# A mixture-of-experts tile's rows gathered whole by four indirect transfers instead of by quarters in sixteen, and spread afterwards by SyncE inside SBUF

## The chip, the cores and the metric

The kernel runs on one core of a Trainium2 chip. The metric is the device time of one execution in microseconds (us). The engines are called PE (TensorE; PEld is its weight load), DVE (VectorE), ACT (ScalarE), POOL (GpSimd) and SP (SyncE). POOL and SP issue DMA transfers. The numbers of the profile come from one execution under the hardware profiler; the timed runs are other executions, without it.

## The reference

The input is 4096 tokens of 512 numbers (4 batches of 1024). Two layers are computed, each with a residual:

```
x = x + attn(layernorm(x))     # linear attention, 16 heads: (elu(q)+1), (elu(k)+1), no softmax over keys
x = x + moe(layernorm(x))      # 8 experts, 2 of them for each token
moe: gates = softmax(x @ gating_w); the 2 largest gates, normalised to sum 1, choose the experts
     an expert takes its first 1280 tokens (capacity); the others are dropped
     h   = relu(rows @ w1[e] + b1[e])         # 512 -> 2048
     out = h @ w2[e] + b2[e]                  # 2048 -> 512
     each token receives the sum of its experts' outputs, weighted by the gates
```

All arrays are float32. The kernel multiplies each float32 matrix as two parts, a rounded high part and the rest (`_hi`, `_lo`), in three matmuls per product (lines 1665, 1668 and 1669).

## The kernel before, in words

**Two stages.** The first stage (about the first 450 us of the profile) is normalisation, attention and routing, in unrolled code. Routing leaves a table in device memory, `slot_table`: for each expert a list of slots, each with a token's number and its gate. The second stage is a loop over the 8 experts. An expert's tokens are worked off in up to three tiles of at most 512 tokens (BT = 4 blocks of 128). Tiles are numbered g, and the program counts how many each expert has at run time (`tiles_of`, L338). In this run 19 tiles go through the loop, after a first one in unrolled code.

**A tile.** PE computes the hidden layer in MC = 16 steps (`first_layer`, L1701); two steps later (LAG = 2) it adds each step's share of the second layer (`second_layer` and its parts, L1720 to L1759). ACT applies the bias and relu (`relu`, L867) and DVE splits the result into high and low part (`hidden`, L1154). A tile has 512, 384 or 320 columns in the first layer. During an expert's last tile, SP loads the next expert's weights in 8 pieces of w1 and 8 of w2 (`load_w1` L506, `load_w2` L513), paced by PE's progress (semaphores `h_full`, `mm2_done`); ACT and DVE split them at fixed steps of the tile (W1_AT: piece j at step 2j + 4; W2_AT: piece j at step 2j + 7) in the same instruction streams as the relus.

**The next tile's rows.** While tile g is computed, POOL runs `tile` (L795). `load_table` (L622) fetches the next tile's list of tokens: as `tab_g`, one slot to a partition, and as `tab_q`, the token numbers once more, laid out by quarters, in eight small transfers (L635, L639). `add_previous` (L693) adds the finished outputs of tile g-1 into the result with four indirect accumulating transfers. `gather_next` (L654) multiplies the numbers by 4 and adds the quarter's number (L659), and then issues sixteen indirect transfers (L665): each of the 128 partitions receives one quarter row, 128 numbers or 512 bytes, of a token. The quarters are laid over partition groups of 32 so that DVE's transpose of 32x32 blocks (`next_turned`, L1127) puts the features on partitions. DVE does it in four pieces at steps 12 to 15 of tile g (TURN_AT), from `xg` to `xq`, and ACT and DVE split `xq` into `et_hi` and `et_lo` at the start of the next tile. `keep_table` (L684) and `hold_table` (L676) pass the tables on.

**What sets the order.** Each engine runs its own stream in order, and semaphores tie the streams. SP's stream in the second stage holds only the weight and bias loads (L569 to L583).

Of the kernel before, what the change touches and what calls it, by code (L numbers as in the profile page):

```python
# [15 lines left out]
I32 = mybir.dt.int32  # L16
ALU = mybir.AluOpType
# [3 lines left out]
P = 128  # L21
# [10 lines left out]
def moe_block(nc, x_in, wq_t, bq, wk_t, bk, wv_t, bv, wo_t, bo, gate_w, w1, b1, w2, b2, out):  # L32
# [36 lines left out]
    with ctx:  # L69
        def sb(name, shape, dt=F32, scope=ctx):  # L70
            return scope.enter_context(nc.sbuf_tensor(name, shape, dt))
# [27 lines left out]
        tab_g = sb("tab_g", [P, BT, 2])  # L99
        tab_m = sb("tab_m", [P, BT, 2])  # L100
        tab_s = sb("tab_s", [P, BT, 2])
        tab_q = sb("tab_q", [P, BT * QUADS])
        quad_rows = sb("quad_rows", [P, BT * QUADS], I32)
        quad_i = sb("quad_i", [P, 2], I32)
        quad_f = sb("quad_f", [P, 1])


        pa = ExitStack()
# [225 lines left out]
        def carry(eng):  # L334

            eng.sem_inc(carrier, 1)

        def tiles_of(eng, e):  # L338

            n = eng.value_load(plan[0:1, slice(e, e + 1) if isinstance(e, int) else bass.ds(e, 1)],  # L340
                               min_val=0, max_val=1024 * (TPE * E + 1) + 1023)
            return (n >> 4) & 3, (n >> 2) & 3, n & 3, n >> 10
# [45 lines left out]
        b1_landed, b1_copied = n_("b1_landed"), n_("b1_copied")  # L388
        b2_landed = n_("b2_landed")
        tabg_landed, tabs_copied = n_("tabg_landed"), n_("tabs_copied")  # L390
        tabq_landed, tabm_copied, quads_done = n_("tabq_landed"), n_("tabm_copied"), n_("quads_done")
        et_turned = n_("et_turned")
        gathered_rows = n_("gathered_rows")
        gathered = [n_(f"gathered{i}") for i in range(BT)]
        added = [n_(f"added{i}") for i in range(BT)]
# [22 lines left out]
        def _(sp):  # L418
# [99 lines left out]

            def load_b2(e):
                b2v = b2[e:e + 1, :] if isinstance(e, int) else b2[bass.ds(e, 1), :]  # L520
                sp.dma_start(b2_cur[:], b2v.rearrange("a d -> (a d)").partition_broadcast(P)).then_inc(b2_landed, 16)
# [44 lines left out]
            for j in range(5, PAIRS):  # L566
                load_w2(0, j)
            sp.wait_ge(plan_ready, 1)
            with sp.Fori(0, E - 1) as e:  # L569
                _, _, extra, before = tiles_of(sp, e)  # L570
                g = before + extra
                for s in range(1, MC + LAG, 2):
                    if s < MC:
                        sp.wait_ge(h_full, MC * g + s + 1)
                        carry(sp)
                        load_w1(e + 1, s // 2)
                    if s > LAG:
                        sp.wait_ge(mm2_done, MC * g + s - LAG + 1 + 4)
                        carry(sp)
                        load_w2(e + 1, s // 2 - 1)  # L580
                sp.wait_ge(y_set, BT * (g + 1))
                carry(sp)
                load_b2(e + 1)  # L583


        @block.gpsimd
        def _(pool):
# [8 lines left out]
            nc.gpsimd.iota(padinit_i[:], [[1, PAD_SLOTS // P]], base=0, channel_multiplier=PAD_SLOTS // P).then_inc(ids_done, 1)  # L596
            nc.gpsimd.iota(grid_i[:, 0], [[0, E], [1, TPE]], base=0, channel_multiplier=0).then_inc(ids_done, 1)
            nc.gpsimd.iota(grid_i[:, 1], [[STRIDE, E], [3 * P, TPE]], base=0, channel_multiplier=0).then_inc(ids_done, 1)
            nc.gpsimd.iota(quad_i[:, 0:1], [[0, 1]], base=0, channel_multiplier=1).then_inc(ids_done, 1)
            nc.gpsimd.memset(rows[:, E, :, 0:1], SLOTS).then_inc(const_set, 1)  # L600
            nc.gpsimd.memset(rows[:, E, :, 1:2], SLOTS + 3 * P).then_inc(const_set, 1)
            pool.wait_ge(const_set, 6)
# [19 lines left out]
            def load_table(e, t):  # L622

                at_ = (slice(e, e + 1) if isinstance(e, int) else bass.ds(e, 1),
                       slice(t, t + 1) if isinstance(t, int) else bass.ds(t, 1))
                first = pool.value_load(rows[0:1, at_[0], at_[1], 0], min_val=0, max_val=SLOTS + PAD_SLOTS - 3 * P)
                last = pool.value_load(rows[0:1, at_[0], at_[1], 1], min_val=0, max_val=SLOTS + PAD_SLOTS - P)
                carry(pool)
                nc.gpsimd.dma_start(tab_g[:, 0:3, :], table[bass.ds(first, 3 * P), :].rearrange("(h p) c -> p h c", p=P)) \
                    .then_inc(tabg_landed, 16)  # L630
                nc.gpsimd.dma_start(tab_g[:, 3, :], table[bass.ds(last, P), :]).then_inc(tabg_landed, 16)
                with nc.allow_non_contiguous_dma(reason="row numbers, by quadrant"):
                    for b in range(QUADS):
                        quad = slice(QUAD * b, QUAD * (b + 1))
                        nc.gpsimd.dma_start(  # L635
                            tab_q[quad, 0:3 * QUADS],
                            table[bass.ds(first, 3 * P), 0:1].rearrange("(q i) c -> i (q c)", i=QUAD)) \
                            .then_inc(tabq_landed, 16)
                        nc.gpsimd.dma_start(  # L639
                            tab_q[quad, 3 * QUADS:4 * QUADS],  # L640
                            table[bass.ds(last, P), 0:1].rearrange("(q i) c -> i (q c)", i=QUAD)) \
                            .then_inc(tabq_landed, 16)

            def gather_second():

# [7 lines left out]

            def gather_next(g):  # L654

                pool.wait_ge(tabq_landed, 128 * (g + 1))
                pool.wait_ge(et_turned, BT * g)
                carry(pool)
                nc.gpsimd.tensor_scalar(quad_rows[:], tab_q[:].bitcast(I32), float(QUADS), quad_f[:], ALU.mult, ALU.add) \  # L659
                    .then_inc(quads_done, 1)  # L660
                pool.wait_ge(quads_done, g)
                carry(pool)
                for h in range(BT):
                    for a in range(QUADS):
                        nc.gpsimd.indirect_dma_start(  # L665
                            out=xg[:, h, P * a:P * (a + 1)], out_offset=None, in_=normed_quads,
                            in_offset=bass.IndirectOffsetOnAxis(ap=quad_rows[:, QUADS * h + a:QUADS * h + a + 1], axis=0),
                        ).then_inc(gathered[h], 16)

            def keep_first():  # L670

# [21 lines left out]
            def add_previous(g):  # L693

                for i, h in enumerate(Y_ORDER):
                    pool.wait_ge(y_done, BT * g + i + 1)
                    carry(pool)
                    nc.gpsimd.indirect_dma_start(  # L698
                        out=out, out_offset=bass.IndirectOffsetOnAxis(ap=tab_s[:, h, 0:1].bitcast(I32), axis=0),
                        in_=ys[:, h, :], in_offset=None, compute_op=ALU.add, bounds_check=T - 1, oob_is_err=False,  # L700
                    ).then_inc(added[h], 16)
# [93 lines left out]
            def tile(g, e, t):  # L795

                load_table(e, t)
                add_previous(g)
                gather_next(g)
                keep_table(g)  # L800
                hold_table(g + 1)

            def expert(e):
                _, _, extra, before = tiles_of(pool, e)
# [7 lines left out]
            _, _, extra, before = tiles_of(pool, E - 1)  # L812
            add_previous(before + extra + 1)
            for h in range(BT):
                pool.wait_ge(gathered[h], 64 * (before + extra))
                pool.wait_ge(added[h], 16 * (before + extra + 1))


# [252 lines left out]
        def _(dve):  # L1071
# [14 lines left out]
            ve_.memset(keep[:, :, 1:NT + 1], 1.0).then_inc(base_zeroed, 1)  # L1086
            ve_.memset(keep[:, :, 0], 0.0).then_inc(base_zeroed, 1)
            dve.wait_ge(base_zeroed, 4)
            dve.wait_ge(ids_done, 7)
            ve_.tensor_scalar(tabinit[:, :, 0].bitcast(I32), tabinit_i[:], PAD_SLOTS - 1, T, ALU.bitwise_and,  # L1090
                              ALU.bitwise_or).then_inc(dconst_done, 1)
            ve_.tensor_scalar(padinit[:, :, 0].bitcast(I32), padinit_i[:], PAD_SLOTS - 1, T + PAD_SLOTS,
                              ALU.bitwise_and, ALU.bitwise_or).then_inc(dconst_done, 1)
            ve_.tensor_copy(jgrid[:], grid_i[:, 0])
            ve_.tensor_copy(rows_f[:, 0], grid_i[:, 1])
            ve_.tensor_scalar(quad_i[:, 1:2], quad_i[:, 0:1], 5, 3, ALU.logical_shift_right, ALU.bitwise_and) \
                .then_inc(ids_done, 1)
            dve.wait_ge(ids_done, 8)
            ve_.tensor_copy(quad_f[:], quad_i[:, 1:2])
            ve_.tensor_copy(ef[:], ei[:]).then_inc(ids_done, 1)  # L1100
            dve.wait_ge(ids_done, 9)
            dve.wait_ge(const_done, 3)

            def matrix_lo(m, half):
# [21 lines left out]

            def next_turned(g, h):  # L1127

                dve.wait_ge(gathered[h], 64 * g)
                ve_.transpose(xq[:, h, :].rearrange("p (a k i) -> p a k i", a=QUADS, k=KC),  # L1130
                              xg[:, h, :].rearrange("p (a i k) -> p a k i", a=QUADS, k=KC)).then_inc(et_turned, 1)

# [870 lines left out]
```

## Time and profile before

| | |
|---|---|
| timed runs | 1952.27 us median of 3 (1951.21 to 1952.30) |
| profiled execution, span from the first to the last instruction | 2100.2 us (the page gives no other time of it) |
| PE busy in it | 1986.0 us, 95% of the span |
| DVE, POOL, ACT busy | 1016.2, 795.0, 630.4 us |
| DMA queue of SP / of POOL | 134.16 MB in 120560 packets / 39.11 MB in 30368 packets |

A busy time adds up an engine's instructions; matmuls overlap, so PE's is rather a sign that it works than of how fast. The chain of waits goes back from the last instruction to what released each one; in it, "issue" is time in which an engine waited for nothing that the profile shows. The profiled execution is 148 us longer than the timed ones.

### The profile page before, as it was taken

The numbers are of one execution on the slowest core, as the hardware profiler recorded it, in microseconds if no ns is written. First come the engines' busy times: TensorE is split into PE (matmuls) and PEld (weight loads), VectorE is DVE, ScalarE is ACT, GpSimd is POOL, SyncE is SP. The second block draws the span as 40 slices with busy tenths as digits, with TensorE's granted clock in tenths as the row PEclk, the third lists the DMA queues.
The fourth block names the chain that finished last, engine by engine and source line by source line (L and its number), as shares of the span: only waits on it lengthen the run. The fifth ranks groups of instructions, "written<-read, shape, count | busy, mean of one in ns | idle before, by whom it ended". The sixth has DMA issues, their size and how long they took to land.

```text
span 2100.2 us, 30903 instructions
## 1 busy us (share of the span) xinstructions
PE 1986.0 (95%) x10114; PEld 1727.4 (82%) x10115; DVE 1016.2 (48%) x1857; ACT 630.4 (30%) x977; POOL 795.0 (38%) x972
## 2 busy tenths in 40 slices
PE   8999999999998898899899999998999999989987
PEld 7899999898887797788778787887878878878876
DVE  5467787687344542463334433623435426335332
ACT  4444444353223321242123222411223223213211
POOL 2123344567634523523541504235324242350441
PEclk9999999999999999999999999999999999999998
DMA  7145554372315310440223304402223133043111
GB/s 200 60 143 161 161 157 144 98 225 85 56 23 140 77 21 14 105 114 14 35 61 100 75 9 111 103 18 35 55 90 94 15 112 101 14 103 103 32 35 14
DMA packets 150990, 174.06 MB, mean 83 GB/s; under 512 B 40366, under 2 KB 94766, under 8 KB 150928
## 3 DMA queue, kind: packets, MB, share of 16 engines
q1 hardware_dynamic: 120560, 134.16, 20.8%
q0 software_dynamic: 30368, 39.11, 10.5%
q8 instruction: 35, 0.57, 0.1%
q14 instruction: 27, 0.22, 0.0%
HBM read 124.33 MB, written 53.11 MB: 84 GB/s over the span
## 4 chain that ended last, share of the span: by engine, by line
PE 89%; issue 5%; another core or an unknown queue 3%; DVE 1%; ACT 1%; DMA 0%; POOL 0%; SPq 0%; DVEq 0%; POOLq 0%; ACTq 0%
PE bank L1665 17%; PE bank L1668 17%; PE bank L1669 17%; PE pair_v L1665 7%; PE pair_v L1668 7%; PE pair_v L1669 7%; PE pair_o L1669 5%; PE pair_o L1668 5%; PE pair_o L1665 5%; PE bank L1839 1%; PE pair_v L1935 1%; PE pair_o L1935 1%; PE bank L1675 0%; ACT h L870 0%
## 5 line engine op out<-in xcount | busy, mean ns | idle before, releaser
L1158 DVE CAST h_hi<-h 128x512 fp32r<-128x512 f32 x320 | 140.0, 437 | 897.7 <-ACT h L870 829.2
L698 POOL DMA_INDIRECT out_dram<-ys,tab_s x80 | 133.6, 1670 | 797.0 <-DVE ys L1151 733.7
L665 POOL DMA_INDIRECT xg<-normed,quad_rows x304 | 299.2, 984 | 103.5 <-issue 86.9
L1665 PE MATMUL bank<-w_hi,h_hi 128*128 128x512 f32 x752 | 300.3, 399 | 11.5 <-issue 11.5
L1668 PE MATMUL bank<-w_lo,h_hi 128*128 128x512 f32 x752 | 301.2, 401 | 9.8 <-issue 9.4
L1669 PE MATMUL bank<-w_hi,h_lo 128*128 128x512 f32 x752 | 300.3, 399 | 8.1 <-issue 7.9
L870 ACT ACTIVATE h<-bank,b_cur 128x512 f32<-128x512 f32 x160 | 110.2, 688 | 608.7 <-PE bank L1669 404.6
L870 ACT ACTIVATE h<-pair_v,b_cur 128x512 f32<-128x512 f32 x160 | 110.2, 689 | 530.4 <-PE pair_v L1669 370.6
L1665 PE MATMUL bank<-et_hi,w_hi 128*128 128x384 f32 (+2 forms) x640 | 234.4, 366 | 12.1 <-ACT h L870 5.6
L1665 PE MATMUL pair_v<-et_hi,w_hi 128*128 128x384 f32 (+2 forms) x640 | 228.6, 357 | 10.3 <-issue 6.0
L1668 PE MATMUL pair_v<-et_lo,w_hi 128*128 128x384 f32 (+2 forms) x640 | 228.4, 357 | 7.5 <-issue 7.5
L1669 PE MATMUL bank<-et_hi,w_lo 128*128 128x384 f32 (+2 forms) x640 | 231.3, 361 | 3.8 <-issue 3.7
L1669 PE MATMUL pair_v<-et_hi,w_lo 128*128 128x384 f32 (+2 forms) x640 | 228.4, 357 | 6.0 <-issue 6.0
L1668 PE MATMUL bank<-et_lo,w_hi 128*128 128x384 f32 (+2 forms) x640 | 231.5, 362 | 1.7 <-issue 1.7
L1160 DVE TENSOR_TENSOR h_lo<-h,h_hi 128x512 fp32r<-128x512 f32 x320 | 222.6, 696 | 11.0
L1665 PEld LDWEIGHTS bank<-w_hi,h_hi 128*128 128x128 f32 x752 | 143.9, 191 | 46.5 <-issue 19.5
L1669 PEld LDWEIGHTS bank<-w_hi,h_lo 128*128 128x128 f32 x752 | 144.4, 192 | 43.1 <-issue 12.7
L1668 PEld LDWEIGHTS bank<-w_lo,h_hi 128*128 128x128 f32 x752 | 144.3, 192 | 37.7 <-issue 14.5
L1665 PEld LDWEIGHTS bank<-et_hi,w_hi 128*128 128x128 f32 x640 | 125.2, 196 | 31.9 <-ACT h L870 7.3
L1665 PEld LDWEIGHTS pair_v<-et_hi,w_hi 128*128 128x128 f32 x640 | 122.2, 191 | 27.1 <-issue 7.5
L1668 PEld LDWEIGHTS pair_v<-et_lo,w_hi 128*128 128x128 f32 x640 | 122.1, 191 | 22.2 <-issue 9.7
L1668 PEld LDWEIGHTS bank<-et_lo,w_hi 128*128 128x128 f32 x640 | 125.0, 195 | 17.0 <-issue 4.3
(292 smaller groups left out, 3728.3 us busy)
## 6 DMA issues: line engine op xcount, KB each, us to landing
w_raw<-L_ffn_w_dram SPq DMA_DIRECT2D x128, 512.0 KB, 3.8
xb<-_attn_hidden_states_dram SPq DMA_DIRECT2D x32, 256.0 KB, 3.4
xr<-_attn_hidden_states_dram SPq DMA_DIRECT2D x32, 256.0 KB, 3.5
out_dram<-x SPq DMA_DIRECT2D x32, 256.0 KB
normed<-x1n SPq DMA_DIRECT2D x32, 256.0 KB
x_quads<-xn SPq DMA_DIRECT2D x21, 256.0 KB
xn<-x_quads SPq DMA_DIRECT2D x21, 256.0 KB, 4.0
a_quads<-at SPq DMA_DIRECT2D x21, 256.0 KB, 2.3
```

What stands on the lines that cost most here:

```text
L665: nc.gpsimd.indirect_dma_start(out=xg[:, h, P * a:P * (a + 1)], out_offset=None, in_=normed_quads, in_offset=bass.IndirectOffsetOnAxis(ap= ...
L698: nc.gpsimd.indirect_dma_start(out=out, out_offset=bass.IndirectOffsetOnAxis(ap=tab_s[:, h, 0:1].bitcast(I32), axis=0), in_=ys[:, h, :], i ...
L870: nc.scalar.activation(h32[:, mm % 2, :], h_bank[mm % 2][:], ACT.Relu, bias=b1_cur[:, mm:mm + 1]) \
L1158: ve_.tensor_copy(h_hi[:, mm % 4, :], h32[:, mm % 2, :]).then_inc(h_split_hi, 1)
L1160: ve_.tensor_tensor(h_lo[:, mm % 4, :], h32[:, mm % 2, :], h_hi[:, mm % 4, :].bitcast(F32), ALU.subtract).then_inc(h_ready, 1)
L1665: ins = mm_(out_, lh, rh, start=(first and c == 0), stop=False, skip_group_check=shared)
L1668: mm_(out_, lh, rl, start=False, stop=False, skip_group_check=shared)
L1669: ins = mm_(out_, ll, rh, start=False, stop=(last and c == n - 1), skip_group_check=shared)
L1839: ins = mm_(dst, q_, kvd[:, b % 2, g, :], start=True, stop=True)
L1935: ins = mm_(dst, kp[:, v % 2, P * g:P * (g + 1)], vx[:, v % 2, g, :], start=(i == 0 and g % 2 == 0), stop=(i == NT - 1), skip_group_check= ...
```

## The change

Four indirect transfers, one for each block of 128 tokens, fetch whole rows of 2 KB, one token to a partition, into `xq`. Their index is `tab_m`, the copy of `tab_g` that exists already, so `tab_q`, `quad_rows` and the eight small loads go. SP then issues sixteen transfers from `xq` to `xg`, inside SBUF, each of 32 partitions by 4 blocks by 512 bytes, which bring the quarters to their partition groups. POOL copies the tables before it gathers, and now waits for the additions to land first. The transpose waits for all sixteen spreads.

```
             def gather_next(g):
-                pool.wait_ge(tabq_landed, 128 * (g + 1))
-                pool.wait_ge(et_turned, BT * g)
-                carry(pool)
-                nc.gpsimd.tensor_scalar(quad_rows[:], tab_q[:].bitcast(I32), float(QUADS), quad_f[:], ALU.mult, ALU.add) \
-                    .then_inc(quads_done, 1)
-                pool.wait_ge(quads_done, g)
+                pool.wait_ge(et_ready, KC * g + KC + 1)
                 carry(pool)
                 for h in range(BT):
-                    for a in range(QUADS):
-                        nc.gpsimd.indirect_dma_start(
-                            out=xg[:, h, P * a:P * (a + 1)], out_offset=None, in_=normed_quads,
-                            in_offset=bass.IndirectOffsetOnAxis(ap=quad_rows[:, QUADS * h + a:QUADS * h + a + 1], axis=0),
-                        ).then_inc(gathered[h], 16)
+                    nc.gpsimd.indirect_dma_start(
+                        out=xq[:, h, :], out_offset=None, in_=normed,
+                        in_offset=bass.IndirectOffsetOnAxis(ap=tab_m[:, h, 0:1].bitcast(I32), axis=0),
+                    ).then_inc(gathered[h], 16)
...
                 load_table(e, t)
                 add_previous(g)
+                keep_table(g)
+                pool.wait_ge(et_turned, BT * g)
+                carry(pool)
+                hold_table(g + 1)
                 gather_next(g)
-                keep_table(g)
-                hold_table(g + 1)
...
+            def spread(g):
+                for h in range(BT):
+                    sp.wait_ge(gathered[h], 16 * g)
+                carry(sp)
+                sp.wait_ge(et_turned, BT * g)
+                carry(sp)
+                for a in range(QUADS):
+                    for b in range(QUADS):
+                        sp.dma_start(xg[QUAD * b:QUAD * (b + 1), :, P * a:P * (a + 1)],
+                                     xq[QUAD * a:QUAD * (a + 1), :, P * b:P * (b + 1)]).then_inc(spread_done, 16)
...
             with sp.Fori(0, E - 1) as e:
                 _, _, extra, before = tiles_of(sp, e)
+                with sp.Fori(0, TPE - 1) as t:
+                    with sp.If(t < extra):
+                        spread(before + t)
                 g = before + extra
+                next_weights(e, g, 1)
+                next_weights(e, g, 3)
+                spread(g)
+                for s in range(5, MC + LAG, 2):
+                    next_weights(e, g, s)
...
             def next_turned(g, h):
-                dve.wait_ge(gathered[h], 64 * g)
+                dve.wait_ge(spread_done, 16 * QUADS * QUADS * g)
```

(`next_weights(e, g, s)` holds the loads of the old loop for one s. The eight loads of `tab_q` in `load_table` and three small instructions that prepared the quarters' numbers go as well; the last expert has a loop of spreads of its own.) The streams of PE, ACT and DVE in the second stage keep their instructions and their order; those of SP and POOL change.

On SP, in an expert's last tile, the second piece of w1 (line 509), the first of w2 (line 515) and the third of w1 follow one another before the change:

```order
L509 ISA [waits h_full]
L509 DMA w_raw<-L_ffn_w_dram 128x4x256
L578 REGISTER_ALU
L515 DMA w_raw<-L_ffn_w_dram 128x2x512 [waits mm2_done]
L509 ISA [waits h_full]
L509 DMA w_raw<-L_ffn_w_dram 128x4x256
```

After it the same place reads so (line 506 is w1, line 512 is w2, line 576 the spread):

```order
L506 ISA [waits h_full]
L506 DMA w_raw<-L_ffn_w_dram 128x4x256
L586 REGISTER_ALU
L512 DMA w_raw<-L_ffn_w_dram 128x2x512 [waits mm2_done]
L572 REGISTER_ALU [waits gathered3,gathered2,gathered0,gathered1]
L576 DMA xg<-xq 32x4x128 [waits et_turned]
L576 DMA xg<-xq 32x4x128 x15
L506 ISA [waits h_full]
L506 DMA w_raw<-L_ffn_w_dram 128x4x256
```

A wait for all four gathers and sixteen transfers now stand ahead of the third piece of w1 and of all the pieces behind it.

On POOL, from the last addition of a tile (line 698) to the end of the tile's work, before the change:

```order
L698 DMA out_dram<-ys,tab_s 5120x512 [waits y_done]
L656 ISA
L659 TENSOR_SCALAR quad_rows<-tab_q,quad_f 128x16 [waits tabq_landed,et_turned]
L665 DMA xg<-normed,quad_rows 128x128 [waits quads_done]
L665 DMA xg<-normed,quad_rows 128x128 x15
L687 REGISTER_ALU
L689 COPY tab_s<-tab_m 128x8 [waits added3,added2,added0,added1]
L678 ISA [waits tabs_copied]
L680 COPY tab_m<-tab_g 128x8 [waits tabg_landed]
```

And after it (line 704 is the addition, lines 695 and 686 the copies, line 671 the gather):

```order
L704 DMA out_dram<-ys,tab_s 5120x512 [waits y_done]
L693 REGISTER_ALU
L695 COPY tab_s<-tab_m 128x8 [waits added3,added2,added0,added1]
L696 REGISTER_ALU
L684 ISA [waits tabs_copied,et_turned]
L686 COPY tab_m<-tab_g 128x8 [waits tabg_landed]
L668 REGISTER_ALU [waits tabm_copied]
L671 DMA xq<-normed,tab_m 128x512 [waits et_ready]
L671 DMA xq<-normed,tab_m 128x512 x3
```

The wait for the additions (`added0` to `added3`) stood behind the gathers and now stands ahead of them, and sixteen gathers have become four.

## Rows read from the trace of the kernel before

**Rows 1.** The page: span, and busy time with instructions of each engine.

```profile
span 2100.2 us, 30903 instructions
PE 1986.0 (95%) x10114; PEld 1727.4 (82%) x10115; DVE 1016.2 (48%) x1857; ACT 630.4 (30%) x977; POOL 795.0 (38%) x972
```

**Rows 2.** The page: chain that ended last, shares of the span.

```profile
PE 89%; issue 5%; another core or an unknown queue 3%; DVE 1%; ACT 1%; DMA 0%; POOL 0%; SPq 0%; DVEq 0%; POOLq 0%; ACTq 0%
```

**Rows 3.** 23 to 41 us into tiles: busy PE, PEld, DVE, ACT, POOL; clock; DMA.

```profile
566.90:584.90 18.00, 14.43 (x64) 11.57 (x62) 2.45 (x4) 0.69 (x1) 12.33 (x15) 0.89 0.20 50
...
2032.80:2050.80 18.00, 12.35 (x43) 10.01 (x42) 3.36 (x6) 2.07 (x3) 6.07 (x8) 0.72 0.10 26
sum 342.00, PE 253.06 PEld 199.54 DVE 71.96 ACT 50.71 POOL 221.48; mean PE 13.32 PEld 10.50 DVE 3.79 ACT 2.67 POOL 11.66
```

**Rows 4.** The same view, 41 to 59 us into each tile.

```profile
584.90:602.90 18.00, 17.87 (x84) 15.96 (x84) 5.51 (x10) 5.00 (x8) 6.25 (x10) 0.92 0.04 3
...
1110.70:1128.70 18.00, 18.00 (x81) 14.88 (x81) 7.29 (x10) 4.92 (x6) 1.14 (x2) 1.00 0.30 88
...
2050.80:2068.80 18.00, 18.00 (x92) 16.29 (x91) 4.48 (x8) 4.66 (x8) 0.00 (x0) 1.00 0.00 0
sum 342.00, PE 341.87 PEld 300.85 DVE 122.69 ACT 99.34 POOL 26.94; mean PE 17.99 PEld 15.83 DVE 6.46 ACT 5.23 POOL 1.42
```

**Rows 5.** Timeline of PE in two tiles: start, duration, idle before and its releaser.

```profile
729.15 0.69 PE L1665 MATMUL bank<-et_hi,w_hi 128*128 128x384 f32 x1 [3.10 <-ACT h L870]
...
1096.28 0.39 PE L1668 MATMUL pair_o<-w_lo,h_hi 128*128 128x512 f32 x1
1099.79 0.58 PE L1669 MATMUL pair_o<-w_hi,h_lo 128*128 128x512 f32 x1 [3.13 <-issue]
...
1103.32 0.59 PE L1668 MATMUL bank<-w_lo,h_hi 128*128 128x512 f32 x1 [1.51 <-issue]
```

**Rows 6.** Timeline of POOL in the same tiles: additions and gathers.

```profile
726.14 0.94 POOL L665 DMA_INDIRECT xg<-normed,quad_rows  x1 [0.30 <-issue]
...
1071.43 1.70 POOL L698 DMA_INDIRECT out_dram<-ys,tab_s  x1 [33.10 <-DVE ys L1151]
...
1077.27 1.75 POOL L698 DMA_INDIRECT out_dram<-ys,tab_s  x1 [0.30 <-issue]
...
1080.53 1.07 POOL L665 DMA_INDIRECT xg<-normed,quad_rows  x1 [0.87 <-POOL quad_rows L659]
...
1099.93 0.94 POOL L665 DMA_INDIRECT xg<-normed,quad_rows  x1 [0.30 <-issue]
```

**Rows 7.** DMA queues from 700 to 2000 us: packets, MB, share of 16 engines.

```profile
q0 software_dynamic: 22384, 30.35, 13.1%
q1 hardware_dynamic: 39264, 51.91, 12.5%
```

**Rows 8.** POOL's groups by line: busy us, mean ns, idle before them.

```profile
L665 POOL DMA_INDIRECT xg<-normed,quad_rows x304 | 299.2, 984 | 103.5 <-issue 86.9 <-POOL quad_rows L659 16.6
...
L649 POOL DMA_INDIRECT xg<-normed,tab_g x4 | 4.9, 1228 | 1.2 <-issue 1.2
```

**Rows 9.** DMA issues: count, KB each, median us to landing.

```profile
w_raw<-L_ffn_w_dram SPq DMA_DIRECT2D x128, 512.0 KB, 3.8
...
a_quads<-at SPq DMA_DIRECT2D x21, 256.0 KB, 2.3
```

**Rows 10.** SP's issues of two lines: duration min/median/max in ns.

```profile
L438 SPq DMA_DIRECT2D x_quads<-xn x21: 370/370/378, 103.0 to 360.5; - x21
...
L515 SPq DMA_DIRECT2D w_raw<-L_ffn_w_dram x64: 372/379/2028, 441.4 to 1936.2; - x64
```

**Rows 11.** Timelines of POOL, ACT and DVE in the tile with least time.

```profile
622.72 1.81 POOL L698 DMA_INDIRECT out_dram<-ys,tab_s  x1 [30.36 <-DVE ys L1151]
...
660.52 1.05 ACT L834 ACTIVATE w_hi<-w_raw 128x1024 fp32r<-128x1024 f32 x1
...
678.15 1.08 DVE L1130 STREAM_TRANSPOSE xq<-xg 128x512 f32<-128x512 f32 x1
```

More of the change, by code:

```diff
@@ L101, in moe_block @@
         tab_s = sb("tab_s", [P, BT, 2])
[L102 to L105, printed above, removed]
         pa = ExitStack()
@@ L390, in moe_block @@
         tabg_landed, tabs_copied = n_("tabg_landed"), n_("tabs_copied")
-        tabq_landed, tabm_copied, quads_done = n_("tabq_landed"), n_("tabm_copied"), n_("quads_done")
+        tabm_copied = n_("tabm_copied")
         et_turned = n_("et_turned")
+        spread_done = n_("spread_done")
         gathered_rows = n_("gathered_rows")
@@ L568, in _, with next_weights @@
             sp.wait_ge(plan_ready, 1)
+            def spread(g):
[8 more added lines that the diff above has]
+                                     xq[QUAD * a:QUAD * (a + 1), :, P * b:P * (b + 1)]).then_inc(spread_done, 16)
+            def next_weights(e, g, s):
+                if s < MC:
+                    sp.wait_ge(h_full, MC * g + s + 1)
+                    carry(sp)
+                    load_w1(e + 1, s // 2)
+                if s > LAG:
+                    sp.wait_ge(mm2_done, MC * g + s - LAG + 1 + 4)
+                    carry(sp)
+                    load_w2(e + 1, s // 2 - 1)
             with sp.Fori(0, E - 1) as e:
                 _, _, extra, before = tiles_of(sp, e)
+                with sp.Fori(0, TPE - 1) as t:
+                    with sp.If(t < extra):
+                        spread(before + t)
                 g = before + extra
[L572 to L580, printed above, removed]
+                next_weights(e, g, 1)
[3 more added lines that the diff above has]
+                    next_weights(e, g, s)
                 sp.wait_ge(y_set, BT * (g + 1))
@@ L583, in _ @@
                 load_b2(e + 1)
+            _, _, extra, before = tiles_of(sp, E - 1)
+            with sp.Fori(0, TPE - 1) as t:
+                with sp.If(t < extra):
+                    spread(before + t)
         @block.gpsimd
@@ L598, in _ @@
             nc.gpsimd.iota(grid_i[:, 1], [[STRIDE, E], [3 * P, TPE]], base=0, channel_multiplier=0).then_inc(ids_done, 1)
-            nc.gpsimd.iota(quad_i[:, 0:1], [[0, 1]], base=0, channel_multiplier=1).then_inc(ids_done, 1)
             nc.gpsimd.memset(rows[:, E, :, 0:1], SLOTS).then_inc(const_set, 1)
@@ L631, in load_table @@
                 nc.gpsimd.dma_start(tab_g[:, 3, :], table[bass.ds(last, P), :]).then_inc(tabg_landed, 16)
[L632 to L642, printed above, removed]
             def gather_second():
@@ L814, in _ @@
             for h in range(BT):
-                pool.wait_ge(gathered[h], 64 * (before + extra))
+                pool.wait_ge(gathered[h], 16 * (before + extra))
                 pool.wait_ge(added[h], 16 * (before + extra + 1))
@@ L1088, in _ @@
             dve.wait_ge(base_zeroed, 4)
-            dve.wait_ge(ids_done, 7)
+            dve.wait_ge(ids_done, 6)
             ve_.tensor_scalar(tabinit[:, :, 0].bitcast(I32), tabinit_i[:], PAD_SLOTS - 1, T, ALU.bitwise_and,
@@ L1095, in _ @@
             ve_.tensor_copy(rows_f[:, 0], grid_i[:, 1])
[L1096 to L1099, printed above, removed]
             ve_.tensor_copy(ef[:], ei[:]).then_inc(ids_done, 1)
-            dve.wait_ge(ids_done, 9)
+            dve.wait_ge(ids_done, 7)
             dve.wait_ge(const_done, 3)
```

## The prediction, made before the changed kernel was run

> **What bounds the kernel now.** I read the page first. PE is busy for 1986.0 of 2100.2 us [rows 1], and the chain that ended last is PE to 89%, with 5% "issue" and 3% from an unknown queue [rows 2]. So PE sets the end, and what counts is where PE stands still. Going through PE's timeline, I found that it stands still once in each of the 19 tiles of the loop, always about 25 to 35 us after the tile's start, and almost nowhere else in the second stage. A call by stretches shows the size. In the 18 us from 23 to 41 us of each tile, PE is busy for 253.06 of 342 us, and the granted clock falls to between 0.7 and 0.9 in nearly all of them, so PE runs at 1.2 GHz for part of the time [rows 3]. In the next 18 us of each tile it is busy for 341.87 of 342 us at full clock [rows 4]. Added up over the nineteen rows, PE starts 968 matmuls in the first set of stretches and 1691 in the second. The first set therefore does the work of 342 x 968/1691 = 196 us in 342: about **146 us** are lost, 7.7 us a tile.
>
> What are these stalls? In one tile PE stands still in the middle of a product, where no semaphore is waited for, and gets one matmul in 1 to 3.5 us, until 1103.32 [rows 5]. In the same tile POOL issues its sixteen gathers from 1080.53 to 1100.87 [rows 6]. The stall begins 16 us after the first gather's issue (1096.67 - 1080.53) and ends 2.5 us after the last (1103.32 against 1100.87). In a tile of 384 columns, where PE is at another place of its code, it gets going again at 729.15, 2.1 us after the last gather's end at 727.08 [rows 5, 6]. So in the profile the stalls belong to the sixteen gathers, and the change would remove their cause, at least in the profile.
>
> **Whether the timed runs have these stalls** decides the sum. The profiled span without them is 2100.2 - 146 = 1954 us. The timed median is 1952.27, and nothing else in the trace makes up the 148 us between the two. I therefore take the stalls for a part of the profiled execution, whatever in the profiling makes them, and the timed runs as nearly free of them. This is the choice on which the forecast rests.
>
> The Trainium skill, "Runtime: NRT & Kernel Launch", section "Instruction fetch mechanics", says that engines draw their code through DMA in blocks of 16 KB, and that a taken branch can leave an engine without code; were the stalls of that kind, timed runs would have them too and the change could save all of 146 us. The trace does not bear it out: from 700 to 2000 us, in which most of the stalls lie, the only queues with packets are POOL's and SP's data queues, and none for code [rows 7].
>
> **The change part by part,** measured from A, the start of the tile's first addition on POOL.
> - *Gathers.* Sixteen by 0.98 us and 0.34 us of idle before each [rows 8], 21.1 us a tile, go. Four come. The same kind of whole-row gather took 1.228 us [rows 8]; with the same idle, 4 x 1.57 = 6.3 us. Eight small table loads go as well. POOL saves 15 us a tile or more, but PE does not wait for POOL in a tile, so this is worth 0.
> - *The wait for the additions*, now ahead of the gathers. The last addition is issued at A + 7.6 [rows 6]. How long it takes to land no row shows; the nearest transfers to land took 2.3 and 3.8 us [rows 9], so A + 9.9 to A + 11.4. The two 128x8 copies stand in both kernels; I leave them out. What is queued behind the wait on POOL is the gathers, issued by A + 16.2 to A + 17.7, and landed, with 2.3 to 3.8 us more, at A + 18.5 to A + 21.5. Nobody but SP waits for that.
> - *SP's sixteen spreads.* A transfer of the same 512-byte pieces took SP 0.370 us, and the longest of the weights' issues 2.03 us [rows 10]. I take 0.37, the row with the same pieces: 5.9 us, done at A + 24.4 to A + 27.4. With 2.03 us it would be 32.5 us; that end stays in the range of unknowns. As for the data, 256 KB in 512-byte pieces landed in 2.3 us [rows 9]; four times that amount takes 2.3 to 9.2 us more, so the spread has landed by A + 26.7 to A + 36.6.
> - *The transpose's new wait.* In the tile with least time (320 columns) it starts at 678.15 - 622.72 = A + 55.4 [rows 11], or A + 47.7 once the stall of 7.7 us is taken out. The cover is at least 11 us: cost 0. Without it, each us would go straight into the next tile's start, 19 times.
> - *The weights queued behind the spread.* Only an expert's last tile has them, 7 tiles. The third piece of w1 is issued after SP's spread instead of at PE's sixth step, and needs some 0.4 us to issue and 3.8 us to land [rows 9, 10]: there by A + 28.6 to A + 31.6. ACT splits it at 660.52 - 622.72 = A + 37.8 in that least tile [rows 11], A + 30.1 without the stall. It is between 1.5 us early and 1.5 us late. PE has up to two steps in hand before it needs what ACT hands on (LAG = 2). A step is 4.4 us here: from ACT's split in step 8 to DVE's first transpose are four, (678.15 - 660.52) / 4 [rows 11]. I count one step only, because ACT's and DVE's own work uses the rest; 4.4 us is more than 1.5, so the late case costs PE nothing either. The pieces behind it follow at once, since their conditions have passed by then. In tiles of 512 columns the steps are longer and the margin larger.
> - *PE, ACT, DVE:* no instruction is added in the second stage, and three tiny ones go in the first, under a us.
>
> The sum is 0 on the path in an execution without the stalls: **1952 us**. The profiled execution should shrink instead, by most of 146 us, from 2100 to between 1950 and 2010. If the cover of the weights were gone, the third rival below gives the price; if the stalls are in the timed runs, the first two.
>
> **The rivals.**
> 1. *A part of the stalls is in the timed runs, and goes.* For it: the profile's recording may lengthen each matmul's start a little, so that the agreement of 1954 with 1952 is chance. If each of the 10114 matmuls [rows 1] starts 3 ns sooner without the profiler, about 30 us of stalls must sit in 1952. Against it: it needs two errors that cancel. Time 1922 to 1947, with 1937 in the middle.
> 2. *The stalls are there in full.* Then 146 us / 10114 = 14.4 ns a matmul have to be the profiler's, and the change gives back all: 1952 - 146 = 1806 us. Against it: every matmul's start must be lengthened by that much, and 1954 must agree with 1952 by chance.
>    The Trainium skill, "TensorE: Matmul & The Clock Gate", section "Wait — 56ns, not 53.3ns?", gives a start to start of N / 2.4 GHz and about 2.5 ns; by it 512 columns start every 215.7 ns, where an undisturbed stretch of a 512-column tile has 81 matmuls in 18 us, 222 ns for one [rows 4]. By that rule about 7 ns x 10114 = 70 us of stalls would be in the timed runs, and the result would be near 1880 us, as an estimate that lies between rivals 1 and 2. No run here shows which holds without the profiler.
> 3. *SP holds the weights too long: slower.* The place is the third piece of w1 in an expert's last tile. It decides once SP's issue takes more than about 0.55 us a spread: 16 x 0.55 = 8.8 us, the piece is there at A + 34.5, 4.4 us after ACT wants it, and the one step that I counted is used up. With 1 us a spread, which lies between the two rows of SP's issues [rows 10], the piece comes at A + 42; the tiles of 320 and 384 columns among the seven, two of them, lose about 7 us each, the others next to nothing: 1952 + 14 = 1966 us. With 2.03 us all seven lose 15 us and more. For it: the longest issue of 2028 ns shows that SP can be held up. Against it: the median is 379 ns.
> 4. *It does not do what it says:* the stalls belong to the loop's code and not to the gathers, stay, and the profile remains at 2100 us. The time is 1952 too. Against it: the stall ends 2.1 to 2.5 us after the last gather in tiles of two widths, at different places of PE's code [rows 5, 6].
>
> **How the numbers follow.** This kernel's measurement can tell a change of about 0.2%, 3.9 us, from none. The forecast has a chance of 0.52, and its own range is 1948.5 to 1956. Rival 1 has 0.22, rival 2 0.08, rival 3 0.14, rival 4 0.04. Faster: 0.22 + 0.08 = 0.30. Same: 0.52 + 0.04 = 0.56. Slower: 0.14. The range goes from 1925, which leaves out rival 2 and the lowest of rival 1, to 1962, which leaves out the larger half of rival 3: about 0.18 outside.
>
> **What would show it.** In the profile after: a span of 1950 to 2010; in the stretches from 23 to 41 us of the tiles PE busy over 330 of 342 us, at a clock near 1.00; POOL's indirect gathers in groups of four, beginning at A + 10 to A + 12; SP's sixteen issues at about 0.37 us each, done by A + 28; no idle time of ACT or PE that ends on a w_raw transfer in more than a us or two; DVE's first transpose without a wait for SP's transfers. I am wrong if the timed median falls together with the profile's span (rivals 1 and 2), if ACT's split of the third piece waits and PE after it (rival 3), or if PE's stalls stay where they were (rival 4).

## The result, and the profile after

The changed kernel takes 1955.4 us (median of 20 runs, 1952.38 to 1960.46) against 1951.78 us (20 runs, 1949.89 to 1954.16): a ratio of 1.0020, 95% interval 1.0014 to 1.0026. It is slower by 3.6 us (2.7 to 5.1), where no change was forecast.

The page of the changed kernel answers to [rows 1]:

```profile
span 1956.0 us, 30814 instructions
PE 1926.5 (98%) x10114; PEld 1697.8 (87%) x10115; DVE 1015.7 (52%) x1855; ACT 630.6 (32%) x977; POOL 464.9 (24%) x564
```

PE has the same 10114 matmuls, and POOL's 972 instructions have become 564. The span lies 144 us below that of [rows 1], while the timed runs went up. The stretches from 23 to 41 us of each tile, as in [rows 3] (busy time of PE, PEld, DVE, ACT and POOL, then the granted clock, the DMA share and GB/s), show that PE now stands still in only one of them:

```profile
639.72:657.72 18.00, 15.74 (x88) 13.89 (x87) 5.57 (x8) 4.43 (x6) 0.05 (x1) 1.00 0.51 145
707.06:725.06 18.00, 18.00 (x92) 16.25 (x91) 4.58 (x9) 3.57 (x6) 0.00 (x0) 1.00 0.25 58
...
sum 342.00, PE 339.74 PEld 299.12 DVE 96.64 ACT 69.06 POOL 1.28; mean PE 17.88 PEld 15.74 DVE 5.09 ACT 3.63 POOL 0.07
```

The one stretch with less than 18.00 lies in the expert's last tile of 320 columns. PE's list of waits (line waited for: us in total, times, longest) puts the loss on ACT, and ACT's on the weights:

```profile
PE pair_v L1669 <- ACT h L878: 2.3, 1, 2.3
```

```profile
ACT w_hi L842 <- DMA w_raw<-L_ffn_w_dram: 16.3, 4, 9.6
```

The chain of work that ended last, in order of time (start, us, what), runs in this place through SP. It is the third rival's mechanism, with every link in a row:

```profile
637.00 3.69 DMA xq<-normed,tab_m
640.99 0.70 SPq L576
641.74 0.64 SPq L576
...
650.81 0.60 SPq L576
651.70 3.88 DMA w_raw<-L_ffn_w_dram
656.57 0.68 ACT h L878
657.29 0.41 PE pair_v L1669
```

The last gather lands, SP issues its sixteen spreads from 640.99 to 651.4, only then the third piece of w1, ACT waits for that piece, and the relu that PE needs stands behind ACT's split. The timelines of ACT and PE say how long each stood:

```profile
655.61 1.06 ACT L842 ACTIVATE w_hi<-w_raw 128x1024 fp32r<-128x1024 f32 x1 [9.55 <-DMA w_raw<-L_ffn_w_dram]
```

```profile
657.29 0.41 PE L1669 MATMUL pair_v<-et_hi,w_hi 128*128 128x320 f32 x1 [2.26 <-ACT h L878]
```

ACT is held for 9.55 us and PE for 2.26. The wait is not the whole price. Four stretches around it show the granted clock, the third number from the end:

```profile
650.00:655.00 5.00, 5.00 (x27) 4.11 (x25) 0.00 (x0) 0.00 (x0) 0.00 (x0) 1.00 0.56 157
655.00:660.00 5.00, 2.74 (x15) 2.61 (x15) 3.27 (x4) 3.86 (x5) 0.00 (x0) 0.88 1.02 352
660.00:665.00 5.00, 5.00 (x23) 4.32 (x22) 4.45 (x7) 3.34 (x6) 0.00 (x0) 0.78 0.92 304
665.00:670.00 5.00, 5.00 (x28) 4.38 (x26) 3.92 (x6) 3.42 (x5) 0.00 (x0) 1.00 0.22 82
```

After the wait the clock falls for part of the time to the lower of its two levels, 1.2 GHz: from 660 to 665 us it is 0.78 of full, and the stretch has 23 matmuls where the next one has 28. How much the tile lost in all is settled by the same tile of the kernel before, below.

### The profile page after: what moved, and what is told of

Same layout as the page of the kernel before. It is cut to its first block, busy times and chain, and to the rows that moved or that the text cites. A ratio compares the mean times of both kernels' runs of the same rounds, so it can differ in the third digit from the quotient of the medians.

```text
span 1956.0 us, 30814 instructions
## 1 busy us (share of the span) xinstructions
PE 1926.5 (98%) x10114; PEld 1697.8 (87%) x10115; DVE 1015.7 (52%) x1855; ACT 630.6 (32%) x977; POOL 464.9 (24%) x564
## 4 chain that ended last, share of the span: by engine, by line
PE 65%; issue 1%; DVE 1%; SPq 1%; DMA 0%; POOL 0%; ACT 0%; POOLq 0%; DVEq 0%; ACTq 0%
PE bank L1669 13%; PE bank L1672 13%; PE bank L1673 13%; PE pair_v L1669 5%; PE pair_v L1673 5%; PE pair_v L1672 5%; PE pair_o L1673 3%; PE pair_o L1672 3%; PE pair_o L1669 3%; SPq L576 0%; DMA w_raw<-L_ffn_w_dram 0%; DMA xq<-normed,tab_m 0%; POOL out_dram L704 0%; DVE et_lo L1144 0%; DVE w_lo L1128 0%
## 5 line engine op out<-in xcount | busy, mean ns | idle before, releaser
L1672 PE MATMUL bank<-w_lo,h_hi 128*128 128x512 f32 x752 | 295.3, 393 | 0.0
L1669 PE MATMUL bank<-w_hi,h_hi 128*128 128x512 f32 x752 | 294.9, 392 | 0.1
L1673 PE MATMUL bank<-w_hi,h_lo 128*128 128x512 f32 x752 | 294.9, 392 | 0.0
L1669 PE MATMUL bank<-et_hi,w_hi 128*128 128x384 f32 (+2 forms) x640 | 227.1, 355 | 3.5 <-DVE et_lo L1144 1.9
L1673 PE MATMUL bank<-et_hi,w_lo 128*128 128x384 f32 (+2 forms) x640 | 225.8, 353 | 0.0
L1672 PE MATMUL bank<-et_lo,w_hi 128*128 128x384 f32 (+2 forms) x640 | 225.3, 352 | 0.0
L1669 PEld LDWEIGHTS bank<-et_hi,w_hi 128*128 128x128 f32 x640 | 120.2, 188 | 20.4 <-DVE et_lo L1144 5.2
L1672 PEld LDWEIGHTS bank<-et_lo,w_hi 128*128 128x128 f32 x640 | 120.2, 188 | 11.8
L1673 PEld LDWEIGHTS pair_v<-et_hi,w_lo 128*128 128x128 f32 x640 | 120.3, 188 | 8.8
```

The source lines that it names most:

```text
L1669: ins = mm_(out_, lh, rh, start=(first and c == 0), stop=False, skip_group_check=shared)
L1672: mm_(out_, lh, rl, start=False, stop=False, skip_group_check=shared)
L1673: ins = mm_(out_, ll, rh, start=False, stop=(last and c == n - 1), skip_group_check=shared)
```

## The experiments

**The spreads behind the third piece.** The edit is made in an expert's last tile:

```
-                next_weights(e, g, 1)
-                next_weights(e, g, 3)
+                for s in (1, 3, 5):
+                    next_weights(e, g, s)
                 spread(g)
-                for s in range(5, MC + LAG, 2):
+                for s in range(7, MC + LAG, 2):
```

> The changed kernel, but in an expert's last tile SP issues the sixteen spreads after the third piece of w1 (and the second of w2) instead of ahead of it. Theory A: the 3.6 us by which the changed kernel is slower come from the third piece of w1 alone, which in the one last tile of 320 columns was issued 33.3 us after the tile's first addition, kept ACT waiting 9.55 us and PE 2.26 us, and cost some 2 us more at the low clock. Then this kernel takes 1952 us (1951 to 1953), the same as before, and neither ACT's 9.55 us nor PE's 2.26 us are in its profile. Theory B: all 19 tiles pay about 0.2 us each, for the transfers inside SBUF or for POOL's new order, wherever SP issues them. Then it stays at 1955.4 us.

Measured: 1951.92 us against 1951.58, ratio 1.0001 (0.9992 to 1.0010). Theory A holds and B falls: everything else of the change is still there, four gathers, POOL's new order, 288 spreads, and it costs nothing that can be measured. ACT takes the third piece without a wait (its timeline):

```profile
644.38 1.05 ACT L842 ACTIVATE w_hi<-w_raw 128x1024 fp32r<-128x1024 f32 x1
```

A later piece is waited for 4.7 us, and PE does not stand for it. SP's timeline of the same tile shows when the third piece can go if nothing stands ahead of it:

```profile
632.53 0.57 SPq L506 DMA_DIRECT2D w_raw<-L_ffn_w_dram  x1
...
642.09 10.40 SPq L576 DMA_DIRECT2D xg<-xq  x16
```

That is 15.7 us after the tile's first addition (616.86 us here). In the changed kernel the piece went at 33.3 us (651.70 less 618.43). The 17.6 us between are of two kinds: SP waited 6.9 us for the four gathers to land, and then issued spreads for 10.7 us.

**Half the dose.** `spread(g, 0)` issues the spreads of a = 0 and 1, `spread(g, 1)` those of a = 2 and 3.

```
+                spread(g, 0)               # eight of the sixteen
+                next_weights(e, g, 5)
+                spread(g, 1)               # the other eight
```

> The changed kernel with half the dose: eight of the sixteen spreads ahead of the third piece of w1, eight behind it. Sixteen took 10.4 us, so the piece is issued 5.2 us sooner. Theory A with a cover of 7.4 us (ACT's split was 9.65 us late and PE stood 2.26 us): the split is about 4.4 us late in the tile of 320 columns, inside the cover, PE does not stand still, and the time is 1952 us (1951 to 1953). If the cover were the 4.4 us that the prediction counted, the same piece would be at its edge and up to 1 us would be left: 1952 to 1953.5. Theory B: 1955.4 us.

Measured: 1952.12 us, ratio 1.0001 (0.9992 to 1.0010). The split is late, and PE's list of waits has no entry for ACT in the loop:

```profile
647.10 1.06 ACT L844 ACTIVATE w_hi<-w_raw 128x1024 fp32r<-128x1024 f32 x1 [3.15 <-DMA w_raw<-L_ffn_w_dram]
```

ACT waited 3.15 us and not 4.4, since gathers land at a somewhat different time in each execution (SP began its spreads 21.3 us after the tile's first addition here, 22.6 in the changed kernel), so this run alone does not tell a cover of 4.4 us from one of 7.4. The next one does.

**Twice the issues, the same bytes.**

```
-                        sp.dma_start(xg[QUAD * b:QUAD * (b + 1), :, P * a:P * (a + 1)],
-                                     xq[QUAD * a:QUAD * (a + 1), :, P * b:P * (b + 1)])...
+                        for h in (0, 2):
+                            sp.dma_start(xg[QUAD * b:QUAD * (b + 1), h:h + 2, P * a:P * (a + 1)],
+                                         xq[QUAD * a:QUAD * (a + 1), h:h + 2, P * b:P * (b + 1)])...
```

> The changed kernel with each spread cut in two (two blocks of 128 tokens each): 32 transfers of 32 KB in every tile, the same bytes. It asks what the 0.645 us of an issue on SP depend on. If on the count of transfers, SP is busy for 20.6 us instead of 10.4, the third piece of w1 comes 10 us later still; by theory A PE then stands some 12.5 us in the 320-column last tile (20 us late less 7.4 us of cover) and some 8 us in the 384-column one (16 late, cover about 8.4), next to nothing in the five of 512 columns, with the low clock 3 to 5 us more: 1972 to 1980 us. If the issue goes with the number of 512-byte pieces, it takes 0.32 us each and the time stays at 1955.4 us. Theory B gives 1955.4, or a few us more if each transfer costs its tile something.

Measured: 1975.89 us, ratio 1.0124 (1.0108 to 1.0139), inside the 1972 to 1980 of theory A. SP's timeline, and then those of ACT and of PE in the tiles of 320 and 384 columns:

```profile
638.26 21.06 SPq L577 DMA_DIRECT2D xg<-xq  x32
```

```profile
663.54 1.06 ACT L843 ACTIVATE w_hi<-w_raw 128x1024 fp32r<-128x1024 f32 x1 [18.96 <-DMA w_raw<-L_ffn_w_dram]
...
875.47 1.06 ACT L843 ACTIVATE w_hi<-w_raw 128x1024 fp32r<-128x1024 f32 x1 [15.79 <-DMA w_raw<-L_ffn_w_dram]
```

```profile
665.23 0.63 PE L1670 MATMUL pair_v<-et_hi,w_hi 128*128 128x320 f32 x1 [11.67 <-ACT h L879]
...
877.16 0.69 PE L1670 MATMUL pair_v<-et_hi,w_hi 128*128 128x384 f32 x1 [7.74 <-ACT h L879]
```

SP takes 21.06 / 32 = 0.66 us a transfer, as much as for one of twice the size: between these two sizes the price goes by the transfer and not by its bytes. What else it depends on was not varied. And the cover, the time by which ACT can be late before PE stands, can be read off twice in the tile of 320 columns: 18.96 - 11.67 = 7.3 us here and 9.55 - 2.26 = 7.3 in the changed kernel. In the tile of 384 columns it is 15.79 - 7.74 = 8.1 us.

**Are the stalls in the timed runs of before?** The kernel before with four of its sixteen gathers (`for a in range(1)`, and the waits for them to match).

> The kernel before with only four of its sixteen gathers in a loop tile (one quarter of each block; the other three quarters of a row keep old numbers, so part of the data is not fetched). It asks whether the stalls of 146 us, which the profile of the kernel before has at its gathers, are in its timed runs. If they belong to the profiled execution alone: the profile's span falls from 2100 to 1950 to 1956 us and the timed median stays at 1952 (1950.5 to 1953). If a part x of them is in the timed runs, the timed median falls by x as well, and the changed kernel's loss on SP is 3.6 us + x instead of 3.6.

Measured: 1950.45 us, ratio 0.9992 (0.9983 to 1.0001), with a span of 1948.8 us and no stalls. By this comparison at most some 3 us of the 146 can have been in the timed runs; the interval reaches just past zero, so even that is not shown. The two repeats below settle it without taking gathers away.

**The same spreads from POOL.** `spread(g)` moves into POOL's stream behind `gather_next(g)`, with POOL's waits.

> The changed kernel with the same sixteen spreads issued by POOL, behind its gathers, instead of by SP: the same data on the same paths, but nothing ahead of the weights on SP. Theory A (the loss is the hold on SP's stream): 1952 us (1951 to 1953), ACT waits for no weights; POOL takes about 16 us for the issues (at some 1 us each, from 23 us after the tile's first addition), landed by 43 us, ahead of the first transpose at 47 us in the tile of 320 columns. If the bytes inside SBUF were what holds the weights' landing up, 1955.4 would stay. If POOL takes more than 1.5 us an issue, transposes are late in narrow tiles and it is slower than 1956.

Measured: 1952.38 us, ratio 1.0003 (0.9994 to 1.0012). The transfers are the same, and only the queue that issues them is another. So it is not the data that holds the weights up, but the place in SP's stream. The changed kernel's own trace agrees: once issued, the third piece landed in 3.88 us, where the weights' median before is 3.8 [rows 9]. POOL took 8.79 us for the sixteen, against the 16 that I expected.

**Transposes one step sooner.** The edit `TURN_AT = {11 + h: h ...}` instead of `12 + h`, once on the kernel with late spreads and once on the kernel before.

> The kernel with the spreads behind the third piece of w1 (which took as long as the kernel before), and DVE's four transposes of the next rows one step sooner, at steps 11 to 14 instead of 12 to 15. It asks whether something is to be had at a tile's end: in an expert's last tile DVE's last transpose stands behind a 1.22 us split of weights at step 15, and the last tiles took 63.2 us against 62.1 (320 columns), 68.2 against 67.1 (384) and 86.5 against 85.9 (512) for tiles without weights. If that is the transpose's place, the two narrow tiles gain 1.1 us each and the five wide ones 0.6 each: 5.2 us, 1946.7 us (1945.5 to 1949). If the split of the rows at a tile's end only waits for the next thing then, or the earlier transposes hold up the step before: 1951 to 1953.

> The kernel before with the transposes at steps 11 to 14 as well. The gain, if it is one, belongs to the transposes' place and not to how the rows are fetched: then this kernel gains the same 5.2 us, 1946.4 us (1945 to 1948.5). If sixteen gathers land too late for step 11 in the narrow tiles, it gains less than the kernel with spreads. Null: 1951.6.

Measured: 1948.65 us, ratio 0.9986 (0.9977 to 0.9995), and 1948.21 us, ratio 0.9984 (0.9975 to 0.9993). Both take some 3 us less than the kernel before (1951.69 us), so the gain belongs to the transposes' place and not to how rows are fetched. It is smaller than the 5.2 us that I expected. In PE's list of waits, two waits of 1.0 us for the next rows are gone, those behind the two narrow last tiles. Where the rest of the 3 us lies was not pursued.

**Eight gathers, and the kernel before again.** Eight gathers a tile (`range(2)`) was to show how the stalls hang on the gathers. Beside it came a surprise: the kernel before with earlier transposes, with all its sixteen gathers a tile, had a span of 1947.2 us and no stalls. So the unchanged kernel before was profiled twice more.

> The kernel before with eight of the sixteen gathers in a loop tile (half of each row keeps old numbers). It asks how the profile's stalls hang on the gathers: with four they were gone. In the kernel before they began 16 us after the first gather, when some twelve of sixteen were issued. If they need more than some twelve gathers in a row, eight give none and the span is 1949 to 1956 us. If each gather costs PE a share, half of 146 us is left: 2020 to 2030 us. The timed run is 1952 either way.

> The kernel before, unchanged, profiled once more. With the transposes one step sooner the same kernel, with all its sixteen gathers in a tile, had a profile of 1947.2 us without the stalls of 146 us. If the stalls belong to sixteen gathers under the profiler, the span is near 2100 us again. If they belong to the one profiled execution that the prediction was read from, it is 1948 to 1953 us, and PE stands nowhere in the stretches from 23 to 41 us of the tiles. Timed 1952 us either way.

> The same kernel before, unchanged, a third profile, because one more can't tell a rare stall from a frequent one. The same two outcomes: near 2100 us, or 1948 to 1953 us. If one of the two repeats shows the stalls and the other doesn't, they come and go between profiled executions of one kernel.

Measured, spans: 1948.8 us with eight gathers, and 1949.2 and 1950.6 us for the unchanged kernel; timed 1950.44, 1950.83 and 1952.24, one run each. In the repeat at 1949.2 us the same stretches as in [rows 3] read:

```profile
636.67:654.67 18.00, 18.00 (x102) 16.33 (x101) 10.22 (x14) 8.06 (x11) 12.03 (x18) 1.00 0.51 151
...
1031.50:1049.50 18.00, 18.00 (x81) 14.93 (x80) 5.89 (x8) 3.97 (x5) 11.88 (x17) 1.00 0.41 118
...
sum 342.00, PE 342.00 PEld 301.52 DVE 105.48 ACT 73.35 POOL 223.87; mean PE 18.00 PEld 15.87 DVE 5.55 ACT 3.86 POOL 11.78
```

POOL is as busy with its gathers as in [rows 3], and PE does not stand at all. The stalls belong to the one profiled execution that the prediction was read from, and the gathers alone do not make them. What made them in it, and why they lay over the gathers there, stays open: of four profiles with sixteen gathers a tile (the first, the two repeats, and the one with earlier transposes) only the first shows them.

**The price in the tile.** With a clean profile of the kernel before the two can be set beside each other. From one tile's first scaled output on DVE to the next tile's, in the tile of 320 columns; the kernel before (the repeat), then the changed kernel, then the one with 32 spreads, whose second row is the tile of 384 columns:

```profile
613.67:676.89 63.22, 62.39 (x338) 55.67 (x336) 39.71 (x56) 26.20 (x36) 29.87 (x33) 1.00 0.56 154
811.09:879.32 68.23, 67.40 (x338) 60.48 (x336) 39.75 (x56) 26.20 (x36) 29.97 (x33) 1.00 0.52 142
```

```profile
616.72:684.06 67.34, 64.25 (x338) 56.84 (x336) 39.68 (x56) 26.06 (x36) 12.92 (x12) 0.97 0.56 160
818.26:886.49 68.23, 67.40 (x338) 60.48 (x336) 39.60 (x56) 26.19 (x36) 12.58 (x12) 1.00 0.56 158
```

```profile
615.25:692.99 77.74, 65.24 (x338) 57.87 (x336) 39.52 (x56) 26.08 (x36) 12.48 (x12) 0.91 0.47 139
827.19:905.85 78.66, 70.11 (x338) 62.65 (x336) 39.55 (x56) 26.19 (x36) 12.63 (x12) 0.93 0.48 137
```

The first row of each is the tile of 320 columns, the second that of 384. The change costs 67.34 - 63.22 = 4.1 us in the first and nothing in the second. That is the measured 3.6 us (2.7 to 5.1): 2.26 us of wait, and 1.9 us by which PE was busy longer over the same 338 matmuls, while the granted clock was down. The same stretches of all 19 tiles add up so, in the repeat and in the changed kernel:

```profile
sum 1387.62, PE 1384.64 PEld 1208.19 DVE 639.54 ACT 401.71 POOL 574.48; mean PE 72.88 PEld 63.59 DVE 33.66 ACT 21.14 POOL 30.24
```

```profile
sum 1391.78, PE 1386.58 PEld 1209.56 DVE 637.22 ACT 401.44 POOL 242.55; mean PE 72.98 PEld 63.66 DVE 33.54 ACT 21.13 POOL 12.77
```

The difference is 4.2 us, and no tile but this one differs by more than 0.1 us. The two profiled spans differ by more, 6.8 us; 3.0 of it lie ahead of the loop's first scaled output (543.54 us in the repeat, 546.58 here), a point that comes at 545.27 us in the other repeat of the unchanged kernel and at 545.01 in the kernel with late spreads. With 32 spreads the two tiles lose 14.5 and 10.4 us, together 24.9, where the times differ by 24.3.

## Why the prediction was wrong

The measured 1955.4 us lies inside the forecast's own range of 1948.5 to 1956. That is no merit of the working: the forecast was no change, and the 3.6 us came by the mechanism of rival 3, which the sum had put at nothing.

**What bounds the kernel, and the choice of 1954 us: right, for a reason that was half wrong.** That the timed runs are nearly free of the stalls holds; so the change had nothing to give back, and rivals 1 and 2 fall. But "the stalls belong to the sixteen gathers, and the change would remove their cause" does not stand against the two repeats, which have the gathers without the stalls. I had one profile and took an agreement in time in 19 tiles of it for the cause. Rival 4's cause, the loop's code, falls by the same repeats, as its profile of 2100 us does by the changed kernel's. The forecast of the profiled span (1950 to 2010 us) came true without being evidence for anything: the kernel before has that span too.

The row of the 512-column tile in the repeat has 81 matmuls in 18 us, as [rows 4], in an execution whose span of 1949.2 us goes with a time of 1950.83 us. So the matmuls' spacing in the profile is that of the timed runs as well. It is 226 ns rather than the prediction's 222, since the count takes in matmuls cut by the ends of the stretch; these two starts of the repeat are eight matmuls apart:

```profile
1035.97 0.39 PE L1665 MATMUL bank<-et_hi,w_hi 128*128 128x512 f32 x1
...
1037.78 0.39 PE L1669 MATMUL bank<-et_hi,w_lo 128*128 128x512 f32 x1
```

The Trainium skill, "TensorE: Matmul & The Clock Gate", section "Wait — 56ns, not 53.3ns?", gives 215.7 ns for matmuls of 512 columns back to back. In this trace each matmul comes with a weight load (10114 and 10115 of them), and no run here separates the two; for this kernel the measurement decides, and the 1880 us worked out from that rule falls.

**The weights queued behind the spread: the step that failed.** The prediction had the third piece of w1 there at A + 28.6 to A + 31.6, and cost at nothing. With A = 618.43 in the tile of 320 columns it landed at 651.70 + 3.88 = 655.58, A + 37.2. By its terms:

- *The wait for the additions, and the gathers.* Tables copied from A + 12.4, gathers issued until A + 19.5, landed when SP starts at A + 22.6; predicted A + 18.5 to A + 21.5. That is about 1 us above the range. The copies began a us after the A + 11.4 by which I had the additions landed at the latest. The two copies that I left out stand, with the waits behind them, for 2.3 us more (630.82 to 633.11); the gathers' issues took 4.8 us instead of 6.3.

```profile
618.43 1.82 POOL L704 DMA_INDIRECT out_dram<-ys,tab_s  x1 [48.12 <-DVE ys L1155]
...
630.82 0.19 POOL L695 COPY tab_s<-tab_m 128x8 f32<-128x8 f32 x1 [4.74 <-issue]
...
633.11 1.02 POOL L671 DMA_INDIRECT xq<-normed,tab_m  x1 [1.01 <-POOL tab_m L686]
...
637.00 0.95 POOL L671 DMA_INDIRECT xq<-normed,tab_m  x1 [0.30 <-issue]
```

- *SP's sixteen spreads, the mis-sized term.* I took 0.37 us a spread from the row with pieces of 512 bytes [rows 10]. It is 0.601 us, or 0.65 from one issue to the next: 10.4 us instead of 5.9. All spreads of the changed kernel, minimum, median and maximum in ns:

```profile
L576 SPq DMA_DIRECT2D xg<-xq x288: 594/601/1286, 572.0 to 1840.9; - x144
```

  These 4.5 us and the one before make the 5.6 us by which the piece came later than the range's end. The row that I chose by the size of its pieces is a transfer of another kind, from SBUF to device memory (`x_quads<-xn`), and a spread with half as many pieces costs as much as a whole one. The same trace had a third row of SP's issues, the pieces of w1, that I did not use. Its median of 0.549 us is just rival 3's turning point:

```profile
L509 SPq DMA_DIRECT2D w_raw<-L_ffn_w_dram x64: 253/549/712, 398.4 to 1928.0; - x64
```

- *When ACT wants it, and the cover.* ACT was ready at 655.61 - 9.55 = 646.06, A + 27.6, where I had A + 30.1 from the disturbed profile less an average stall. The cover, of which I counted 4.4 us as one step, was 7.3. That is nearly two steps: in the repeat ACT's relus follow one another every 3.82 us in this tile (642.31, 646.13) and every 4.19 in the tile of 384 columns, where the cover was 8.1. So almost all of LAG = 2 was in hand. By luck the two errors nearly cancel: a piece that lands after A + 34.9 makes PE wait, and I had A + 34.5.

**Rival 3 was the mechanism, with the right place and the wrong size.** It set the turning point at 0.55 us a spread and forecast 1966 us for 1 us a spread; the spread took 0.65, 0.1 us beyond the point, and 16 x 0.1 = 1.6 us of wait is near the 2.26 measured. I gave it 0.14, because I took the median of the wrong row for its price, although 0.37 and 2.03 stood there as ends and the point lay just above the lower. What the rival's price left out is the clock: after each wait of PE a further 1.9 to 2.9 us were lost while the granted clock was down, so a wait of 2.26 us cost 4.1. The issues alone were not the whole delay either. With a landing of 3.9 us the piece may go until about A + 31.0 without harm. The wait for the gathers alone would let it go at A + 22.6, and the spreads alone, without that wait, at about A + 26.4 (an estimate: A + 15.7 as with late spreads, and 10.7 us). By these rows it takes both together to pass the edge; with the wait and half of the issues the piece went at A + 26.9, and PE did not stand.

**The other terms hold.** The transposes' cover, the gathers and POOL's saved time are worth nothing on the path, and the added wait on POOL delays nobody but SP, as the kernel with late spreads shows: the whole change without SP's place takes the time of before.

## What to carry to other kernels

Transfers that are added to a queue are priced by their issues on that queue and by what they wait for, and the first to look at is what stood behind them: here a wait of 6.9 us and 10.4 us of issues in front of a load cost 4.1 us in the tile of 320 columns, which has the shortest steps, and nothing in the one of 384. Where a cover of a few us decides, take the issue's price from both sides and give the rival the weight of the part of that range that lies beyond its turning point. And a wait that shows in one profile of a kernel and in none of its timed runs is not to be given a cause before a second profile has it.

## What the runs showed of the hardware

- One execution of a kernel can carry 146 us of stalls of PE, ACT and DVE, in every tile at the same place, that two other executions of the same kernel do not have. POOL, which issued its gathers all through, was as busy in it as in the repeat (221.48 and 223.87 us in the stretches of [rows 3]).
- SP's issue of a transfer inside SBUF took 0.60 us for 64 KB and for 32 KB alike; POOL issued the same sixteen in 8.79 us, 0.55 us each, where SP needed 10.4.
- A single wait of 2.26 us on PE was enough for the granted clock to fall to the lower of its two levels for part of the stretch from 655 to 665 us, which cost 1.9 us more; behind waits of 11.67 and 7.74 us the further loss was 2.9 and 2.7 us (mean granted clock of those tiles 0.91 and 0.93).
